# Two transposes of a row sweep moved within their row pair, in a convolution and expert kernel

## The chip, the core and the metric

The kernel runs on one core of a Trainium2 chip. The metric is the device time of one execution in microseconds, the median of several runs. The engines are TensorE (PE, with its weight loads listed as PEld), VectorE (DVE), ScalarE (ACT), GpSimd (POOL) and SyncE (SP), which here only issues DMAs.

## The reference

The input is a tensor of 16 x 64 x 36 x 100 (batch, channel, row, column). It is normalised over channels. Four recurrent sweeps follow: down over the rows, up over the rows, right over the columns, left over the columns. In each, every new row (or column) is itself plus the relu of a 9-tap convolution of the row just made. The input is added to the result. Then every position is a token of 64 channels: it is normalised, a router picks two of eight experts, and the weighted expert outputs are added.

```python
def sweep_fwd(seq, w):
    def step(carry, row):
        new = row + relu(conv1d(carry, w))
        return (new, new)
    _, out = scan(step, seq[0], seq[1:])
    return concatenate([seq[:1], out], axis=0)
...
x = x + conv_ref(ln_c(x), w_d, w_u, w_r, w_l)   # down, up, right, left
t = to_tokens(x)
t = t + ffn_ref(ln_t(t), router_w, router_b, expert_w, expert_b)
```

## The kernel before

**Layout.** The 128 partitions hold 64 channels of even columns and 64 of odd columns. The batch is cut into two groups (g = 0, 1) of eight. act_buf holds all 36 rows. It is also seen as 18 row pairs j, each 1600 elements wide, 800 per row.

**The down sweep** (32 to 240 us) is what the change touches. Before row t of group g can be made, TensorE runs row_step: 15 matmuls of up to 400 columns (five shifts, times three products of rounded and remainder parts). Then VectorE adds relu(psum) to the row in place (line 696), ScalarE rounds it into carry part 0 (line 455), and VectorE makes carry part 1, the remainder (line 699). The two groups alternate, so that one group's row step runs while the other's chain of VectorE and ScalarE work is done.

The unit of the loops is the row pair: down_pair(i, slot) makes rows 2i+1 and 2i+2 in four row steps m = 0 to 3 (m // 2 gives the row, m % 2 the group). TensorE, VectorE and ScalarE each have a down_pair with the same four places; GpSimd and SyncE follow by semaphores. Pairs alternate between slot 0 (tile scratch) and slot 1 (tile spare).

**Row preparation.** The rows of the first two pairs are normalised at the start. The rows of every later pair are normalised token by token beside the sweep. For pair i this is done in two parts, part 0 (7 tiles of 128 tokens, 896 elements) and part 1 (6 tiles, 768 elements, the last one 64 tokens), numbered n = 2i and n = 2i+1:

- SyncE loads the tokens from x_tok when the turn of two pairs earlier has read the slot (s_tt).
- VectorE sums over channels (line 676: part 0 in place m=0, part 1 in m=1).
- ScalarE makes the means (line 408, same places), GpSimd subtracts them (line 307, s_ce), ScalarE squares (line 415: part 0 in m=1, part 1 in m=2).
- VectorE sums the squares (line 683: part 0 in m=2, part 1 in m=3, each behind the add of its place), ScalarE makes the inverse deviation with Ln and Exp (lines 422 and 424: m=2 and m=3), GpSimd multiplies (line 314, s_sc).
- TensorE transposes the tiles into PSUM (turn, line 995); it waits for s_sc of the same n and for s_ev of the turn two before, whose PSUM buffer it takes over. ScalarE copies them to act_buf (evict, line 430, s_ev), where the add of the pair that owns the row waits for them.

Before, TensorE makes the turns of pair i-1 in pair i: part 0 after row step m=0, part 1 after m=2. ScalarE evicts them in the places m=0 and m=2 of pair i. down_pair(HP - 2, 0) at the end has no new tokens to prepare and turns the last ones.

**Around it.** Before pair 1, the front normalises the first eight quarter rows with matmuls (lines 976 and 983) and starts rows 1 and 2. Between pair 1 and pair 2, TensorE makes two small products for the expert weights (lines 1026 and 1027), and VectorE a chain of operations on them (lines 664, and 729 to 743). After the down sweep come the up sweep (line 956 too, to 424 us), the column sweeps (line 1045, 429 to 887 us) and the token stage (lines 1074 to 1123).

Of the kernel before, what the change touches and what calls it, by code (L numbers as in the profile page):

```python
# [6 lines left out]
F32R = mybir.dt.float32r  # L7
# [5 lines left out]
def metaformer_kernel(nc, x, x_tok, x_col, w_d, w_u, w_r, w_l, router_w, router_b, expert_w, expert_b, out):  # L13
# [4 lines left out]
    HP, P, G, W, BG = out.shape  # L18
# [21 lines left out]
    with ctx:  # L40
        def sb(name, shape, dt=F32):
            return ctx.enter_context(nc.sbuf_tensor(name, shape, dt))

        def sem(name):
            return ctx.enter_context(nc.semaphore(name))
# [49 lines left out]
        mean_w = sb("mean_w", [P, P])  # L95
        cl_w = sb("cl_w", [P, HW])
        center_w = sb("center_w", [P, P])
        bias_row = sb("bias_row", [P, E])
        sqt = sb("sqt", [P, 2, TC, 2, C])
        eps_c = sb("eps_c", [P, 3])  # L100
        rank_w = sb("rank_w", [P, NG, E])
        ew = sb("ew", [P, E * C + E])
# [48 lines left out]
        def later(n):  # L151

            return not isinstance(n, int) or n > 0
# [33 lines left out]
        s_wv = sem("s_wv")  # L187
        s_cmean = sem("s_cmean")
        s_em = sem("s_em")
        s_d = sem("s_d")  # L190
        s_sq = sem("s_sq")
        s_v = sem("s_v")
# [205 lines left out]
        def _(act):  # L398
# [4 lines left out]
            def token_means(n, part):  # L403

                act.wait_ge(s_ms, n + 1)
                if later(n - 1):
                    act.wait_ge(s_ce, n - 1)
                act.activation(tmean[part], tsum[part], ACT.Copy, scale=-1.0 / C).then_inc(s_mn, 1)

            def token_squares(n, slot, part):  # L410

                act.wait_ge(s_ce, n + 1)
                if later(n - 1):
                    act.wait_ge(s_sv, n - 1)
                act.activation(squares[part], by_token[slot][part], ACT.Square).then_inc(s_sq3, 1)

            def token_inverse(n, part):

                act.wait_ge(s_sv, n + 1)
                if later(n - 1):  # L420
                    act.wait_ge(s_sc, n - 1)
                act.activation(tln[part], tsq[part], ACT.Ln, bias=eps_c[:, 0:1], scale=1.0 / C).then_inc(s_ln3, 1)
                act.wait_ge(s_ln3, n + 1)
                act.activation(tinv[part], tln[part], ACT.Exp, scale=-0.5).then_inc(s_rs, 1)

            def evict(n, j, part):

                lo, hi = PT[part][0] * P, min(PT[part][1] * P, REG)
                act.wait_ge(s_tt, n + 1)
                act.activation(act_buf[:, :].rearrange("p (j r) -> p j r", j=HP)[:, j, lo:hi], twin[FLIP[part]][:, :, :].rearrange("p b n -> p (b n)")[:, 0:hi - lo],  # L430
                               ACT.Copy).then_inc(s_ev, 1)
# [21 lines left out]
            def down_round(t, g):  # L453
                act.wait_ge(s_new[g], t)
                act.activation(carry[:, 0, g], rows[:, t, g], ACT.Copy).then_inc(s_h[g], 1)  # L455

            def down_pair(i, slot, now=True):

                n = 2 * i
                for m in range(CH):  # L460
                    down_round(2 * i + 1 + m // G, m % G)
                    if m == 0:
                        if now:
                            token_means(n, 0)
                        evict(n - 2, i + 1, 0)
                    elif m == 1:
                        if now:
                            token_means(n + 1, 1)
                            token_squares(n, slot, 0)
                    else:  # L470
                        if now:
                            token_inverse(n + m - 2, m - 2)
                        if m == 2:
                            if now:
                                token_squares(n + 1, slot, 1)
                            evict(n - 1, i + 1, 1)

            square_front(0)
            square_front(1)
# [24 lines left out]
            inv_std_front(7)  # L504
            token_inverse(1, 1)
            down_pair(1, 1)
            act.wait_ge(s_wu, 16)
            act.activation(vw[:, 1, 0], raw_w[:, 1], ACT.Copy).then_inc(s_wh, 1)
            with act.Fori(1, HP // 2 - 1) as i:
                for slot in range(2):  # L510
                    down_pair(2 * i + slot, slot)
            down_pair(HP - 2, 0, now=False)
            for g in range(G):
                down_round(H - 1, g)
# [123 lines left out]
        def _(dve):  # L638
# [19 lines left out]
            nc.vector.tensor_tensor(center_w[:, :], ident[:, :], mean_w[:, :], ALU.subtract).then_inc(s_cst, 1)  # L658

            dve.wait_ge(s_cst, NCST)  # L660

            def low_weights(k):
                dve.wait_ge(s_wh, k + 1)
                nc.vector.tensor_tensor(vw[:, k, 1], raw_w[:, k], vw[:, k, 0].bitcast(F32), ALU.subtract).then_inc(s_wv, 1)
# [281 lines left out]
        def _(pe):  # L946
# [3 lines left out]
            def row_step(t, k, g):  # L950
                acc = banks[CONV[g]]

                def taps(wpart, cpart, first, final):
                    for si, s in enumerate(SHIFTS):
                        lo, hi = max(0, -s) * BG, min(WP, WP - s) * BG
                        last = mm(acc[:, lo:hi], vw[:, k, wpart, si], carry[:, cpart, g, lo + s * BG:hi + s * BG],  # L956
                                  start=first and si == 0, stop=final and si == SH - 1)
                    return last

                pe.wait_ge(s_h[g], t)  # L960
                taps(0, 0, True, False)
                if not isinstance(t, int) or t > 1:
                    taps(1, 0, False, False)
                    pe.wait_ge(s_l[g], t)
                    taps(0, 1, False, True).then_inc(s_mm[g], 1)
                else:
                    pe.wait_ge(s_wv, 1)
                    taps(1, 0, False, False)
                    pe.wait_ge(s_l[g], t)
                    taps(0, 1, False, True).then_inc(s_mm[g], 1)  # L970
# [8 lines left out]
            def variance_front(k):  # L979
                pe.wait_ge(s_sq, k + 1)  # L980
                if k >= 2:
                    pe.wait_ge(s_ln, k - 1)
                mm(banks[VAR0[k % 2]][:, 0:NC], mean_w[:, :], early[:, 0, k % 4],
                   start=True, stop=True).then_inc(s_v, 1)

            def turn(n, slot, part):

                pe.wait_ge(s_sc, n + 1)
                if later(n - 1):
                    pe.wait_ge(s_ev, n - 1)  # L990
                lo, hi = PT[part]
                for p in range(lo, hi):
                    k = TAIL if p == TILES - 1 else TN
                    o = p - lo
                    last = mm(twin[FLIP[part]][:, o // 4, o % 4 * TN:o % 4 * TN + k], by_token[slot][part][0:k, o * P:(o + 1) * P],  # L995
                              ident[0:k, 0:k], start=True, stop=True, is_transpose=True)
                last.then_inc(s_tt, 1)

            def down_pair(i, slot):

                for m in range(CH):
                    row_step(2 * i + 1 + m // G, 0, m % G)
                    if m % G == 0:
                        turn(2 * i - 2 + m // G, 1 - slot, m // G)

            pe.wait_ge(s_cst, NCST)
            center_front(0)
# [13 lines left out]
            center_front(7)  # L1021
            variance_front(7)
            pe.wait_ge(s_xn, 2 + FRONT)
            down_pair(1, 1)
            pe.wait_ge(s_eraw, 6 * 16)
            mm(banks[PREP[0]][:, 0:E * C], mean_w[:, :], ew[:, 0:E * C], start=True, stop=True)
            mm(banks[PREP[1]][:, 0:E], mean_w[:, :], ew[:, E * C:], start=True, stop=True).then_inc(s_cmean, 1)
            with pe.Fori(1, HP // 2 - 1) as i:
                for slot in range(2):
                    down_pair(2 * i + slot, slot)  # L1030
            down_pair(HP - 2, 0)
            for g in range(G):
                row_step(H - 1, 0, g)
            pe.wait_ge(s_wv, 2)
# [201 lines left out]
```

## Time and profile before

| | before |
|---|---|
| median of 3 runs | 1320.25 us (1317.81 to 1320.88) |
| the profiled execution | 1320.88 us |
| its span in the trace | 1319.1 us |
| mean granted TensorE clock | 0.987 |
| TensorE matmuls busy | 1260.3 us, 96% |
| TensorE weight loads busy | 1154.2 us, 88% |
| VectorE, ScalarE, GpSimd busy | 754.0, 563.9, 563.8 us |

How to read it: times are microseconds from the span's start unless marked ns. A timeline row gives start, duration, engine, line of the kernel, operation, the tiles written and read, shapes, a count where several like instructions were merged, and in brackets how long the engine had been idle before and what released it ("issue": nothing that the profile shows). A row of a table of stretches gives the stretch, its length, the busy time of PE, PEld, DVE, ACT and POOL with the number of instructions, the mean granted TensorE clock as a share of 2.4 GHz, the mean busy share of the DMA engines, and GB/s. A row of waits gives who waited for whom, the sum in us, how often, and the longest.

### The profile page before, as it was taken

The page shows a single profiled execution, that of the slowest core. Times are in us where ns is not written, and L with a number is a line of the kernel's source. Part 1 is how long each engine was busy: PE and PEld are TensorE (multiplying, and loading weights), DVE is VectorE, ACT ScalarE, POOL GpSimd, SP SyncE. Part 2 cuts the span into 40 slices and gives each one's busy share as a digit, 9 for nine tenths or more (in the row PEclk, how much of TensorE's full clock was granted, in tenths as well). Part 3 has the DMA queues.
Part 4 walks back from the last instruction along what each step waited for, and adds up shares of the span by engine and source line. Part 5 has one row for each costly group of instructions (what it writes and reads, how often), then busy time and mean ns, then how long its engine had stood idle before and what let it go on. Part 6 is the DMA issues. An engine that isn't in the chain of part 4 may idle for free.

```text
span 1319.1 us, 33694 instructions
## 1 busy us (share of the span) xinstructions
PE 1260.3 (96%) x11564; PEld 1154.2 (88%) x11564; DVE 754.0 (57%) x1629; ACT 563.9 (43%) x1603; POOL 563.8 (43%) x702
## 2 busy tenths in 40 slices
PE   7999999999998999999999999996999999999996
PEld 5999999999998999999999999995777767677775
DVE  4666665555555222222222222227999999999996
ACT  5455555343344222222200000005777777677774
POOL 2355454000000000000044444445898988989896
PEclk9999999999999999999999999997999999999999
DMA  4122222000000000000011222110010101001011
GB/s 158 53 68 75 64 66 82 0 0 0 0 0 0 0 0 0 0 0 0 0 45 67 67 67 65 52 40 0 28 52 26 52 26 51 27 28 50 26 52 51
DMA packets 15532, 47.49 MB, mean 36 GB/s; under 512 B 2928, under 2 KB 3184, under 8 KB 15472
## 3 DMA queue, kind: packets, MB, share of 16 engines
q1 hardware_dynamic: 15328, 46.28, 10.3%
q8 instruction: 47, 0.77, 0.3%
q10 hardware_dynamic: 144, 0.33, 0.1%
q14 instruction: 13, 0.11, 0.0%
HBM read 31.86 MB, written 14.75 MB: 35 GB/s over the span
## 4 chain that ended last, share of the span: by engine, by line
PE 79%; DVE 8%; issue 5%; POOL 3%; ACT 3%; DVEq 0%; DMA 0%; ACTq 0%; POOLq 0%
PE twin L1045 35%; PE twin L956 28%; PE twin L1109 6%; PE twin L1074 4%; PE twin L1123 3%; PE twin L995 2%; POOL x_in L371 2%; PE twin L1090 1%; DVE act_buf L897 1%; POOL scratch L376 1%; DVE spare L888 1%; DVE late L888 1%; DVE parts L832 1%; DVE scratch L888 1%; ACT x_in L565 1%
## 5 line engine op out<-in xcount | busy, mean ns | idle before, releaser
L1045 PE MATMUL twin<-kbuf,late 128*128 128x136 f32 (+2 forms) x3940 | 458.2, 280 | 5.0 <-DVE kbuf L800 5.0
L1045 PEld LDWEIGHTS twin<-kbuf,late 128*128 128x128 f32 x3940 | 458.0, 192 | 5.3 <-DVE kbuf L800 5.3
L956 PE MATMUL twin<-parts 128*128 128x384 f32 (+2 forms) x2070 | 382.2, 344 | 4.0 <-DVE act_buf L669 2.2
L956 PEld LDWEIGHTS twin<-parts 128*128 128x128 f32 x2070 | 369.8, 189 | 7.4 <-DVE act_buf L669 2.9
L327 POOL TENSOR_TENSOR act_buf<-kbuf,x_in 128x144 f32 (+1 forms) x198 | 96.8, 489 | 562.9 <-DVE kbuf L806 562.9
L806 DVE SCALAR_TENSOR_TENSOR kbuf<-twin,act_buf 128x144 f32<-128x144 f32 x394 | 121.4, 308 | 337.2 <-PE twin L1045 337.2
L1109 PE MATMUL twin<-em,parts 64*128 64x512 f32 x1404 | 226.3, 423 | 0.6 <-ACT scratch L601 0.6
L564 ACT ACTIVATE sqt<-twin 128x384 f32<-128x384 f32 (+1 forms) x90 | 40.4, 449 | 266.4 <-PE twin L1074 264.1
L548 ACT ACTIVATE act_buf<-kbuf 128x144 f32 x196 | 63.2, 323 | 167.5 <-DVE kbuf L806 167.5
L1109 PEld LDWEIGHTS twin<-em,parts 64*128 64x128 f32 x1404 | 121.6, 189 | 14.8 <-issue 3.1
L1074 PEld LDWEIGHTS twin<-cl_w,act_buf 64*128 64x128 f32 x936 | 61.3, 191 | 30.0 <-ACT x_in L565 17.2
L696 DVE SCALAR_TENSOR_TENSOR act_buf<-twin,act_buf 128x400 f32 (+1 forms) x70 | 40.2, 574 | 77.0 <-PE twin L956 53.6
L520 ACT ACTIVATE parts<-scratch 128x400 fp32r<-128x400 f32 x68 | 36.6, 538 | 106.7 <-DVE scratch L756 106.7
L1074 PE MATMUL twin<-cl_w,act_buf 64*128 64x72 f32 x936 | 71.9, 282 | 9.8 <-DVE scratch L863 5.4
L455 ACT ACTIVATE parts<-act_buf 128x400 fp32r (+1 forms) x70 | 37.7, 538 | 85.9 <-DVE act_buf L696 85.9
L888 DVE TENSOR_TENSOR scratch<-twin,scratch 128x512 f32<-128x512 f32 (+1 forms) x90 | 71.1, 790 | 2.2 <-PE twin L1109 2.2
L371 POOL TENSOR_TENSOR x_in<-x_in,stat 128x384 f32<-128x384 f32 (+1 forms) x90 | 67.2, 747 | 0.0
L1123 PEld LDWEIGHTS twin<-ident,scratch 64*128 64x128 f32 x1152 | 48.6, 140 | 19.4 <-issue 6.2
L759 DVE TENSOR_TENSOR parts<-scratch,parts 128x400 fp32r<-128x400 f32 x68 | 39.2, 576 | 41.1 <-ACT parts L520 41.1
L357 POOL TENSOR_TENSOR spare<-spare 128x512 f32<-128x512 f32 x45 | 57.3, 1283 | 11.2 <-ACT spare L601 10.3
L1090 PE MATMUL twin<-ident,x_in 128*128 128x128 f32 x234 | 45.1, 294 | 16.0 <-DVE parts L832 10.7
L756 DVE SCALAR_TENSOR_TENSOR scratch<-twin,act_buf 128x400 f32<-128x400 f32 x68 | 39.1, 575 | 36.9 <-PE twin L956 36.4
(119 smaller groups left out, 1586.9 us busy)
## 6 DMA issues: line engine op xcount, KB each, us to landing
x_in<-x_col SPq DMA_DIRECT2D x20, 720.0 KB, 4.1
result<-act_buf SPq DMA_DIRECT2D x36, 400.0 KB, 2.9
scratch<-x_tok SPq DMA_DIRECT2D x8, 448.0 KB, 3.3
spare<-x_tok SPq DMA_DIRECT2D x8, 448.0 KB, 3.3
scratch<-x_tok SPq DMA_DIRECT2D x8, 384.0 KB, 3.1
spare<-x_tok SPq DMA_DIRECT2D x8, 384.0 KB, 3.1
x_in<-x SPq DMA_DIRECT2D x3, 400.0 KB, 5.3
x_in<-x SPq DMA_DIRECT2D x2, 200.0 KB, 4.0
```

The costliest lines, as they stand in the source:

```text
L327: nc.gpsimd.tensor_tensor(cols[:, :, g, w], kbuf[:, g], x_blk[:, slot, i, g], ALU.add).then_inc(s_cb[g], 1)
L357: nc.gpsimd.tensor_tensor(buf[:, 0:4], buf[:, 0:4], buf[:, 4:8], ALU.add).then_inc(s_ps, 1)
L371: nc.gpsimd.tensor_tensor(xn, src[:, :, :, 0:C], inv.to_broadcast([P, k, 2, C]), ALU.mult).then_inc(s_xn2, 1)
L548: act.activation(cols[:, :, g, w], kbuf[:, g], ACT.Copy).then_inc(s_cb[g], 1)
L806: nc.vector.scalar_tensor_tensor(kbuf[:, g], banks[CONV[g]][:, 0:NH].rearrange("p (j b) -> p j b", j=HP), 0.0, cols[:, :, g, w], ALU.max, ...
L888: nc.vector.tensor_tensor(dst, src, scl, ALU.mult).then_inc(s_g, 1)
L956: last = mm(acc[:, lo:hi], vw[:, k, wpart, si], carry[:, cpart, g, lo + s * BG:hi + s * BG], start=first and si == 0, stop=final and si == ...
L1045: last = mm(banks[CONV[g]][:, lo * BG:hi * BG], hw[:, k, si], kbuf[:, g, lo + s:hi + s].rearrange("p j b -> p (j b)"), start=si == 0, stop ...
L1074: last = mm(twin[pair][:, q, HW * i:HW * (i + 1)], flat[half, tile_lo(p):tile_lo(p) + TN], cl_w[half, :], start=True, stop=True)
L1090: last = mm(banks[bank][:, TN * i:TN * (i + 1)], xn_tok[:, TC * c + i, :], ident[:, :], start=True, stop=True, is_transpose=True)
L1109: last = mm(twin[(TILES * slot + p) % 2][:, q, 0:E * C], tok[half, slot, l, span], em[half, b], start=k == 0, stop=k == len(TERMS) - 1)
L1123: last = mm(banks[SUMS[r]][:, col:col + C], stage(slot, p)[half, e], ident[half, half], start=e == 0, stop=e == count - 1, is_transpose=True)
```

## The change

On TensorE, down_pair makes the turn of part 1 of the pair before after row step m=0 (it was after m=2), and the turn of part 0 of its own pair after m=3 (it was after m=0 of the next pair). The turn of part 0 of pair 0 is put ahead of down_pair(1, 1), and the last down_pair makes no turn of its own. On ScalarE, evict of part 1 goes from place m=2 to the end of place m=1. Two tiles mean_r and center_r and a semaphore are added; VectorE copies mean_w and center_w into them after the constants are made, and nothing reads them.

```diff
+        mean_r = sb("mean_r", [P, P], F32R)
+        center_r = sb("center_r", [P, P], F32R)
...
+        s_cr = sem("s_cr")
...
                         if now:
                             token_means(n + 1, 1)
                             token_squares(n, slot, 0)
-                    else:
-                        if now:
-                            token_inverse(n + m - 2, m - 2)
+                        evict(n - 1, i + 1, 1)
+                    elif now:
+                        token_inverse(n + m - 2, m - 2)
                         if m == 2:
-                            if now:
-                                token_squares(n + 1, slot, 1)
-                            evict(n - 1, i + 1, 1)
+                            token_squares(n + 1, slot, 1)
...
             dve.wait_ge(s_cst, NCST)
+            nc.vector.tensor_copy(mean_r[:, :], mean_w[:, :]).then_inc(s_cr, 1)
+            nc.vector.tensor_copy(center_r[:, :], center_w[:, :]).then_inc(s_cr, 1)
...
-            def down_pair(i, slot):
+            def down_pair(i, slot, now=True):
 
                 for m in range(CH):
                     row_step(2 * i + 1 + m // G, 0, m % G)
-                    if m % G == 0:
-                        turn(2 * i - 2 + m // G, 1 - slot, m // G)
+                    if m == 0:
+                        turn(2 * i - 1, 1 - slot, 1)
+                    elif m == 3 and now:
+                        turn(2 * i, slot, 0)
...
             pe.wait_ge(s_xn, 2 + FRONT)
+            turn(0, 0, 0)
             down_pair(1, 1)
...
-            down_pair(HP - 2, 0)
+            down_pair(HP - 2, 0, now=False)
```

## Rows read from the trace of the kernel before

**Rows 1.** The page, span and part 1: busy time by engine.

```profile
span 1319.1 us, 33694 instructions
...
PE 1260.3 (96%) x11564; PEld 1154.2 (88%) x11564; DVE 754.0 (57%) x1629; ACT 563.9 (43%) x1603; POOL 563.8 (43%) x702
```

**Rows 2.** Timeline of TensorE's weight loads, one steady row pair.

```profile
102.59 0.86 PEld L995 LDWEIGHTS twin<-ident,spare 128*128 128x128 f32 x7
103.42 5.32 PEld L956 LDWEIGHTS twin<-parts 128*128 128x128 f32 x30
108.72 0.64 PEld L995 LDWEIGHTS twin<-ident,spare 128*128 128x128 f32 x5
...
109.73 5.28 PEld L956 LDWEIGHTS twin<-parts 128*128 128x128 f32 x30
115.01 0.86 PEld L995 LDWEIGHTS twin<-ident,scratch 128*128 128x128 f32 x7
```

**Rows 3.** Busy time by stretch: 13 row pairs, then two shorter stretches.

```profile
65.41:226.59 161.18, 161.18 (x950) 157.24 (x950) 103.13 (x156) 86.92 (x182) 82.61 (x53) 1.00 0.24 73
...
54.97:59.12 4.15, 4.15 (x15) 4.15 (x15) 2.82 (x5) 2.67 (x5) 3.41 (x2) 0.59 0.02 4
885.00:892.00 7.00, 4.86 (x67) 4.55 (x66) 1.72 (x4) 2.28 (x7) 2.31 (x6) 1.00 0.00 0
```

**Rows 4.** Waits from 65.41 to 226.59, the only one of TensorE.

```profile
PEld twin L995 <- issue: 2.2, 13, 0.2
```

**Rows 5.** Timeline of VectorE, ScalarE and GpSimd in the same pair.

```profile
106.58 0.57 DVE L696 SCALAR_TENSOR_TENSOR act_buf<-twin,act_buf 128x400 f32 x1 [1.46 <-PE twin L956]
...
108.16 0.94 ACT L415 ACTIVATE squares<-scratch 128x896 f32<-128x896 f32 x1
...
109.27 0.57 DVE L696 SCALAR_TENSOR_TENSOR act_buf<-twin,act_buf 128x400 f32 x1 [0.78 <-PE twin L956]
...
109.76 1.08 DVE L683 TENSOR_REDUCE tnum<-squares 128x14 f32<-128x896 f32 x1
109.97 0.54 ACT L455 ACTIVATE parts<-act_buf 128x400 fp32r x1 [0.87 <-DVE act_buf L696]
...
111.21 0.22 ACT L424 ACTIVATE tnum<-tnum 128x14 f32<-128x14 f32 x1
...
111.50 1.69 POOL L314 TENSOR_TENSOR scratch<-scratch,tnum 128x896 f32<-128x896 f32 x1 [1.68 <-ACT tnum L424]
112.07 0.74 ACT L430 ACTIVATE act_buf<-twin 128x704 f32 x1
...
114.98 1.48 POOL L314 TENSOR_TENSOR scratch<-scratch,tnum 128x768 f32<-128x768 f32 x1 [1.78 <-ACT tnum L424]
```

**Rows 6.** Timeline at 892 us, where TensorE waits for GpSimd.

```profile
892.20 0.83 POOL L371 TENSOR_TENSOR x_in<-x_in,stat 128x384 f32<-128x384 f32 x1
...
893.08 0.31 PEld L1090 LDWEIGHTS twin<-ident,x_in 128*128 128x128 f32 x3 [1.32 <-POOL x_in L371]
```

**Rows 7.** Timeline of VectorE at the start of the kernel.

```profile
1.78 0.29 DVE L658 TENSOR_TENSOR center_w<-ident,mean_w 128x128 f32<-128x128 f32 x1
...
5.82 0.83 DVE L664 TENSOR_TENSOR parts<-scratch,parts 128x640 fp32r<-128x640 f32 x1 [3.75 <-ACT parts L440]
```

**Rows 8.** Timeline of TensorE's weight loads, end of pair 1 and pair 2.

```profile
45.69 0.36 PEld L1026 LDWEIGHTS twin<-ew,mean_w 128*128 128x128 f32 x2
...
46.83 2.62 PEld L956 LDWEIGHTS twin<-parts 128*128 128x128 f32 x15
...
54.97 4.16 PEld L956 LDWEIGHTS twin<-parts 128*128 128x128 f32 x15 [2.07 <-ACT parts L455]
...
60.13 5.29 PEld L956 LDWEIGHTS twin<-parts 128*128 128x128 f32 x30
```

**Rows 9.** Timeline of VectorE, first add of pair 2.

```profile
53.69 0.57 DVE L696 SCALAR_TENSOR_TENSOR act_buf<-twin,act_buf 128x400 f32 x1
```

**Rows 10.** Timeline of the weight loads after the column stage.

```profile
888.73 3.03 PEld L1074 LDWEIGHTS twin<-cl_w,act_buf 64*128 64x128 f32 x52 [2.21 <-issue]
```

## The prediction

> **What bounds the kernel now.** I read the page's first part, then the stage that the change touches (the down sweep, 32 to 240 us), in this order: TensorE's weight loads in order of time, the waits, and all engines around one row pair. On the page TensorE is busy 96% of the span [rows 1]. The weight loads of one steady pair [rows 2] are the skeleton of everything below. Loads are used because each matmul here has one and they issue back to back. The x7 group at 102.59 is the turn of part 0, the x30 at 103.42 are two row steps of 15, the x5 group at 108.72 opens the turn of part 1 (6 transposes), the x30 at 109.73 are two more row steps, and at 115.01 the next part 0 begins. So a pair takes 115.01 - 102.59 = 12.42 us; 13 pairs take 161.18 us, in which TensorE is busy all of the time at full clock [rows 3]. In that stretch TensorE's only listed wait is 2.2 us of issue in 13 places [rows 4]: it never waits for another engine. Any wait put into this stage therefore lengthens the kernel one for one, and no saving elsewhere in the stage can pay it back.
>
> **What is moved.** The 32 turns stay 32 and transpose the same tiles. Two things about them change. (a) The turn of part 1 of pair i-1 goes from after row step m=2 to after m=0 of pair i. Its tokens were scaled during the end of pair i-1, so I must check only that they are ready. (b) The turn of part 0 of pair i was made after m=0 of pair i+1; it is now made after m=3 of pair i, one row step and one turn earlier. It waits for s_sc, that is for GpSimd's scaling of those very tokens (line 314), which ends a chain that row step m=2 starts.
>
> **That chain, from the trace** [rows 5]. Let E2 be where TensorE is done issuing row step m=2, which before is where the turn of part 1 begins, 108.72. VectorE's add (L696) of m=2 starts at 109.27. VectorE runs in order, so the sum of squares of part 0 (L683, 1.08 us) comes behind it at 109.76, although ScalarE's squares, which began at 108.16 and took 0.94, were there at 109.10. Then ScalarE's Ln and Exp (Exp starts 111.21), then GpSimd's scaling from 111.50 for 1.69 us, to 113.19. That is E2 + 4.47 us. Before, the turn that reads it came at 115.01, 1.82 us after it was ready. This slack hides the chain now, and the change spends it.
>
> After the change only row step m=3 stands between E2 and that turn: 5.28 / 2 = 2.64 us [rows 2]. One correction: the add of m=2 follows its row step by 109.27 - 108.72 = 0.55 where a turn follows, but m=1, where a row step follows, has 106.58 - (103.42 + 5.32/2) = 0.50; so the chain is 0.04 shorter. One addition: TensorE resumes 893.08 - (892.20 + 0.83) = 0.05 us after a GpSimd operation that it waits for [rows 6]. The new wait is 4.47 - 0.04 + 0.05 - 2.64 = **1.84 us per pair**. I bound it by 1.75 (no latency, 0.04 more off) and 1.95 (both corrections the other way). Even if the sum of squares did not queue behind the add (109.76 back to 109.10), 1.84 - 0.66 = 1.18 us would be left.
>
> Who stands behind it: the 7 transposes (0.82 us, from 102.59 to 103.42), then the s_h wait and all 15 matmuls of the next pair's m=0, and through them VectorE's add, ScalarE's rounding and every later row step. Nothing else can run on TensorE, since it takes its matmuls in program order. The wait can't shorten itself either: the chain counts from E2, and E2 moves with TensorE.
>
> **Part 1.** Before, its scaling starts at 114.98, which is 2.61 us after the end of row step m=3 (109.73 + 2.64), and takes 1.48 [rows 5]. Now m=3 ends at E2 + 2.64, so the scaling is over near E2 + 6.7. The turn now comes at E2 + 2.64 + 1.84 + 0.82 + 2.65 = E2 + 7.95. No wait. Cost nothing, cover 1.2 us.
>
> **ScalarE's evict of part 1** (0.74 us, 112.07) goes from m=2 to m=1, behind the squares of part 0, which end at 109.10; it would end near 109.84. With the row step 0.04 earlier the next rounding (L455) is wanted at 109.93, so it fits by 0.1 us. If it did not fit, ScalarE would still have the idle time between L455's end (109.97 + 0.54 = 110.51) and the Exp chain, which waits for L683's end at 110.84. Cost nothing; without that cover at most 0.74 per pair. In return ScalarE is free at m=3, whose add now comes 1.0 us earlier relative to E2. No consumer on TensorE needs it that early, so it brings nothing.
>
> **SyncE's loads** of later tokens wait for the turns and start earlier for both parts; they take nothing from TensorE. **The two copies** to mean_r and center_r feed nothing. They stand on VectorE after the constants (the 128x128 subtraction there took 0.29 us) and ahead of L664, which starts at 5.82 after 3.75 us of idling [rows 7]. Two operations of about 0.3 us lie wholly in that idle time. Cost nothing, 0.6 us if uncovered.
>
> **The first pairs.** The turn of part 0 of pair 0 now stands before pair 1 in place of after its m=0, so it only changes places with a row step. Pair 1 then gets its new 1.84 us wait, but there it is absorbed. Before, TensorE started row step m=2 of pair 2 at 54.97 after 2.07 us of idling [rows 8], because VectorE was working through the expert-weight operations and made the add for m=0 only at 53.69 [rows 9]. The new order: m=3 of pair 1 ends at 45.69, turn at 47.53 to 48.35, the two preparation products (46.83 - 45.69 = 1.14) to 49.49, m=0 (2.62) to 52.11, turn of part 1 (1.01) to 53.12, m=1 (2.65) to 55.77. The carry of m=0 is there at 54.97, so m=2 runs from 55.77 to 58.41 and m=3 starts there; before it started at 60.13. That is 1.72 us gained, made of the idle time and of the half-clock row step behind it (4.16 in place of 2.64).
>
> **Sum.** Waits in pairs 2 to 15: 14 x 1.84 = 25.8. Less 1.7 from the first pairs: **+24.1 us**. The later stages keep their order. Against the profiled execution, 1320.88 us with a span of 1319.1, this gives 1345.0 (span 1343.2); the median of the runs, 1320.25, is 0.6 lower, so I predict 1344.5. With the bounds of the wait: 14 x 1.75 - 3 = +21.5 to 14 x 1.95 - 0 = +27.3, so 1341.5 to 1348.
>
> **The clock.** What a 1.8 us wait does to TensorE's clock, two rows of this trace answer differently. After the 2.07 us at 52.93 the next 4.15 us ran at a granted mean of 0.59, so part of it at 1.2 GHz, and the row step took 4.16 in place of 2.64, 1.5 us lost [rows 8, 3]. But TensorE's loads were also idle for 2.21 us before 888.73, and the clock stayed at 1.00 through the stretch 885 to 892 [rows 10, 3]. My wait is shorter than both, and dense row steps stand on either side. I take full clock as likelier.
>
> **Rivals.** (1) The clock falls in some or all of the new waits. Each time costs another 1.5 us. Half of 14 gives +10.5: 1355; all of them +21: 1365.5. For it speaks the 52.93 row, against it the 885 row and the shorter wait. The Trainium skill has the rule on this side ("TensorE: Matmul & The Clock Gate", section "A second HAM failure mode: psum-queue depth-cycling"): short idles between groups of matmuls can make the clock swing between its levels, and the time goes in re-warming. By that rule each of the 14 waits could bring a cold restart.
> (2) The other side: the scaling is ready when TensorE arrives, and only the first-pair gain is left, at most 2.07 + 1.5 = 3.6 us: 1316.7 to 1318.5. This decides only if the wait per pair is under 1.72 / 14 = 0.12 us, so 1.7 us of the chain E2 + 4.47 would have to vanish; nothing in the rows is removed from it.
> (3) The evict does not fit and pushes the chain by up to its 0.74 us: 14 more times 0.3 to 0.74, giving 1349 to 1355. The 0.1 us margin is thin, but the idle time behind it covers the first 0.3.
> (4) The chain is partly shorter than read (0.66 less, as above): 14 x 1.18 - 1.7 = +14.8, 1335.
>
> **How the numbers follow.** Forecast 0.62, rival 1 0.26, rival 3 0.05, rival 4 0.03, rival 2 0.04. 1344.5 is the likeliest. The range goes from 1341 to 1357, the upper end taking in the clock falling in about half of the waits and rival 3; below it lie rivals 2 and 4, above it the clock falling nearly always. The half-clock stretches at the later stage borders can shift by a row step's worth either way (1.5 us), which lies inside. About 0.3% (4 us) is what a measurement of this kernel can tell from no change. Rival 2 alone gives no slowdown, and at its best it just misses that bound: faster 0.01, same 0.04, slower 0.95.
>
> **What would show it.** In the changed trace the weight loads of a pair take 14.2 to 14.3 us, and the wait list has a new entry, the turn's x7 loads waiting for GpSimd's scaling (L314 before, the line moves with the diff), 14 or 15 times and about 1.8 us each. The granted clock in the stage stays 1.00 (rival 1: it does not, and row steps behind the wait take about 4 us). The x5 turn has no wait. The first long idle (2.07 before 54.97) is gone. The stage ends some 24 us later, and the up sweep, column and token stages take what they took. I am wrong if the x7 loads don't wait, or if another engine's instruction takes their place.

## The result and the profile after

| | before | after |
|---|---|---|
| median | 1319.72 us (4 runs) | 1343.25 us (4 runs, 1342.75 to 1344.64) |
| ratio after / before | | 1.0181, 95% interval 1.0164 to 1.0199 |
| span of the profiled execution | 1319.1 us | 1342.3 us |
| mean granted TensorE clock | 0.987 | 0.986 |

The change made the kernel 1.8% slower, 23.5 us. The prediction said 1344.5, which is 1.2 us above the measured median.

The weight loads of one steady pair after the change, to set beside [rows 2] (the turn is line 998 now, the row step line 959):

```profile
106.65 0.75 PEld L998 LDWEIGHTS twin<-ident,spare 128*128 128x128 f32 x7 [1.90 <-issue]
...
109.98 0.64 PEld L998 LDWEIGHTS twin<-ident,spare 128*128 128x128 f32 x5
...
110.99 7.96 PEld L959 LDWEIGHTS twin<-parts 128*128 128x128 f32 x45
```

The x7 turn of part 0 has an idle time of 1.90 us ahead of it that was not there. The x5 turn of part 1 has none. The three row steps m=1 to m=3 now stand in one block of 45. The load's releaser is printed as "issue"; the matmul of the same turn names the real one, in the timeline of the next pair:

```profile
116.81 0.57 DVE L699 SCALAR_TENSOR_TENSOR act_buf<-twin,act_buf 128x400 f32 x1 [0.76 <-PE twin L959]
117.31 1.07 DVE L686 TENSOR_REDUCE tnum<-squares 128x14 f32<-128x896 f32 x1
117.51 0.54 ACT L458 ACTIVATE parts<-act_buf 128x400 fp32r x1 [0.20 <-DVE act_buf L699]
...
118.75 0.21 ACT L427 ACTIVATE tnum<-tnum 128x14 f32<-128x14 f32 x1
...
119.04 1.69 POOL L317 TENSOR_TENSOR scratch<-scratch,tnum 128x896 f32<-128x896 f32 x1 [1.65 <-ACT tnum L427]
...
120.86 0.98 PE L998 MATMUL twin<-ident,scratch 128*128 128x128 f32 x7 [1.60 <-POOL scratch L317]
```

This is the chain of [rows 5]: add of m=2, sum of squares, Exp, scaling. Row step m=2 ends at 110.99 + 7.96 x 2 / 3 = 116.30, the scaling at 120.73, 4.43 us later. The waits of the stage (60 to 260 us) have the new entries at the side of TensorE, where [rows 4] had 2.2 us of issue alone:

```profile
PEld twin L998 <- issue: 29.0, 28, 1.9
...
PE twin L998 <- POOL scratch L317: 11.2, 7, 1.6
PE twin L998 <- POOL spare L317: 11.2, 7, 1.6
```

Fourteen waits. The table of stretches shows the clock over all but the last 0.65 us of the thirteen pairs between the first and the last of them, to compare with the first row of [rows 3]:

```profile
64.04:248.00 183.96, 163.89 (x949) 156.31 (x949) 102.46 (x157) 86.33 (x182) 81.96 (x52) 1.00 0.21 64
```

At full clock all along, TensorE is busy 163.89 us of 183.96. The first and last x7 turns are these:

```profile
64.04 0.75 PEld L998 LDWEIGHTS twin<-ident,scratch 128*128 128x128 f32 x7 [1.90 <-issue]
...
248.65 0.75 PEld L998 LDWEIGHTS twin<-ident,spare 128*128 128x128 f32 x7 [1.90 <-issue]
```

So a pair takes (248.65 - 64.04) / 13 = 14.20 us in place of 161.18 / 13 = 12.40. The 23.2 us between the spans are 14 x 1.80 = 25.2 in these pairs, less 1.5 in pairs 1 and 2, plus 0.9 at the start, less 1.4 behind the stage. The last two were not tested by a run of their own, and the traces show where they lie. At the start, TensorE's weight loads reach their full speed later in this execution (from 10.26 us on, against 8.04 before). The same is so in the trace of no_copies (10.52), so the two added copies are not the reason. Of the 1.4 us, 0.9 lie in the column sweeps, whose first 10 us have a granted clock of 0.80 against 0.71 before.

The first pairs, for [rows 8]:

```profile
48.75 0.75 PEld L998 LDWEIGHTS twin<-ident,spare 128*128 128x128 f32 x7 [2.16 <-POOL spare L317]
...
54.18 7.96 PEld L959 LDWEIGHTS twin<-parts 128*128 128x128 f32 x45
```

The idle time of 2.07 us in pair 2 and the half-clock row step behind it are gone, and the wait in pair 1 is 2.16 us.

### The profile page after: what moved, and what is told of

It is laid out like the page before. It is cut to its first block, busy times and chain, and to the rows that moved or that the text cites. A ratio compares the mean times of both kernels' runs of the same rounds, so it can differ in the third digit from the quotient of the medians.

```text
span 1342.3 us, 33681 instructions
## 1 busy us (share of the span) xinstructions
PE 1264.3 (94%) x11564; PEld 1152.8 (86%) x11564; DVE 753.9 (56%) x1631; ACT 563.6 (42%) x1603; POOL 562.8 (42%) x702
## 4 chain that ended last, share of the span: by engine, by line
PE 77%; DVE 9%; issue 5%; POOL 5%; ACT 3%; DVEq 0%; DMA 0%; POOLq 0%; ACTq 0%
PE twin L1051 34%; PE twin L959 25%; PE twin L1115 6%; PE twin L1080 5%; PE twin L1129 4%; PE twin L998 2%; POOL x_in L374 1%; DVE tnum L686 1%; POOL spare L317 1%; DVE spare L891 1%; DVE act_buf L900 1%; POOL scratch L317 1%; PE twin L1096 1%; DVE parts L835 1%; DVE scratch L891 1%
## 5 line engine op out<-in xcount | busy, mean ns | idle before, releaser
L458 ACT ACTIVATE parts<-act_buf 128x400 fp32r (+1 forms) x70 | 37.6, 537 | 109.4 <-DVE act_buf L699 109.4
```

## The experiments

Each run was timed against the kernel before on the same chip.

| run | median us | before beside it | ratio, 95% interval |
|---|---|---|---|
| turns_m0_m1 | 1319.11 | 1319.61 | 0.9994 (0.9985 to 1.0003) |
| only_part0_moved | 1330.95 | 1319.61 | 1.0086 (1.0071 to 1.0102) |
| sum_ahead_of_add | 1363.43 | 1319.61 | 1.0333 (1.0317 to 1.0349) |
| evict_back | 1343.50 | 1319.61 | 1.0184 (1.0168 to 1.0199) |
| sum_and_inverse_ahead | 1342.35 | 1318.68 | 1.0179 (1.0163 to 1.0194) |
| longer_wait | 1374.70 | 1318.68 | 1.0418 (1.0402 to 1.0434) |
| no_copies | 1342.89 | 1318.68 | 1.0181 (1.0166 to 1.0197) |
| prep_in_last_pair | 1315.88 | 1318.68 | 0.9980 (0.9971 to 0.9989) |
| part1_after_m1 | 1323.35 | 1319.23 | 1.0033 (1.0020 to 1.0046) |
| wait_between | 1356.87 (1 run) | 1319.23 | |
| change_and_prep | 1342.68 | 1319.70 | 1.0175 (1.0158 to 1.0192) |

### Is it the early turn of part 0?

**turns_m0_m1**, against the changed kernel:

```diff
-                    if m == 0:
-                        turn(2 * i - 1, 1 - slot, 1)
-                    elif m == 3 and now:
-                        turn(2 * i, slot, 0)
+                    if m < 2:
+                        turn(2 * i - 2 + m, 1 - slot, m)
...
-            turn(0, 0, 0)
```

> The changed kernel, but the turn of part 0 goes back to where it was (after m=0 of the next pair) and the turn of part 1 comes after m=1 (before: m=2). ScalarE's early evict stays. Theory of the chain (the wait for GpSimd's scaling of part 0 is the whole loss): no wait on the turns, pair period 12.4 us, and the 2.07 us of idling in pair 2 is partly filled by the turn of part 1, so 1317.5 to 1319.5 us against 1320. Rival (the earlier evict on ScalarE, or having turn 1 early, costs): the period stays clearly over 12.4 us and the time over 1325.

The loss is gone. Its weight loads have no wait on a turn, and a pair takes 89.82 - 77.39 = 12.43 us:

```profile
77.39 0.86 PEld L998 LDWEIGHTS twin<-ident,spare 128*128 128x128 f32 x7
...
89.82 0.86 PEld L998 LDWEIGHTS twin<-ident,scratch 128*128 128x128 f32 x7
```

The time is that of the kernel before. The gain that I allowed for in pair 2 is there in the trace: the idle time is 1.65 us in place of 2.07, no half-clock row step follows, and the pair takes 15.1 us in place of 17.1. It does not show in the medians, which differ by 0.5 us with an interval from 2.0 us less to 0.4 us more. The earlier evict and a turn of part 1 that comes one row step earlier cost nothing. The change has that turn two row steps earlier; there its own trace, with no idle time ahead of the x5 load, is the evidence.

**only_part0_moved**, against the kernel before (with the front turn and the `now` argument as in the change):

```diff
-                    if m % G == 0:
-                        turn(2 * i - 2 + m // G, 1 - slot, m // G)
+                    if m == 2:
+                        turn(2 * i - 1, 1 - slot, 1)
+                    elif m == 3 and now:
+                        turn(2 * i, slot, 0)
```

> The kernel before, with the turn of part 0 alone moved to the end of its own pair (after m=3); the turn of part 1 stays after m=2, its evict too. Chain theory: the chain still takes 4.47 us from the end of m=2, but now a turn (1.01 us) and a row step (2.64) stand before the turn that waits, so the net loss falls from 1.8 to about 0.8 us a pair: 14 x 0.8 - 1.5 = +9.7, some 1330 us, with waits of about 0.9 us on the x7 loads. Rival (the loss is a fixed cost of turning within the pair, whatever stands between): the loss stays at 1.8 us a pair, 1343 us.

11.3 us slower, where 10 were expected. Half the loss comes back when one turn (1.01 us) is put between row step m=2 and the turn that waits:

```profile
76.78 0.75 PEld L995 LDWEIGHTS twin<-ident,spare 128*128 128x128 f32 x7 [0.97 <-ACT act_buf L430]
```

The wait is 0.97 us against 1.90. The load names ScalarE's line, whose semaphore the turn waits for too; the matmuls, in this run's list of waits, name GpSimd:

```profile
PE twin L995 <- POOL spare L314: 4.6, 7, 0.7
PE twin L995 <- POOL scratch L314: 4.6, 7, 0.7
```

Of the two GpSimd is the later: its scaling ends at 76.66, and ScalarE's evict had ended at 76.27. So the loss is no fixed price of turning within the pair. It is the chain's length less what TensorE has to do meanwhile.

**evict_back**, on ScalarE against the changed kernel:

```diff
-                        evict(n - 1, i + 1, 1)
...
                         if m == 2:
                             token_squares(n + 1, slot, 1)
+                            evict(n - 1, i + 1, 1)
```

> The changed kernel, with ScalarE's evict of part 1 back in place m=2, so only TensorE's order differs from before. Chain theory: ScalarE is not on the path, the time is that of the changed kernel within 1 us (1343), the wait of the turn 1.9 us. Rival (the moved evict squeezes ScalarE and is part of the loss): the time falls by several us, towards 1335.

1343.5 us, the time of the changed kernel; the place of the evict on ScalarE has no part in the loss.

**no_copies** takes out the two tiles, the semaphore and the two lines

```diff
-            nc.vector.tensor_copy(mean_r[:, :], mean_w[:, :]).then_inc(s_cr, 1)
-            nc.vector.tensor_copy(center_r[:, :], center_w[:, :]).then_inc(s_cr, 1)
```

> The changed kernel without the two tiles, the semaphore and the two copies on VectorE. Theory: they lie in idle time, the same time as the changed kernel within 1 us (1343). Rival (they delay the start): about 0.5 us less, which these rounds could hardly tell.

Same time, 1342.89. In the changed kernel's trace the two casts take 0.23 and 0.22 us at 2.10 and 2.24, and VectorE is idle for 2.84 us behind them.

### What sets the chain's length?

**sum_ahead_of_add**, on VectorE against the changed kernel:

```diff
             def down_step(t, g, between, ahead=None):
                 row = rows[:, t, g]
+                if ahead:
+                    ahead()
                 dve.wait_ge(s_mm[g], t)
...
+                    def ahead():
+                        if now and m == 2:
+                            square_sums_front(n, 0)
```

> The changed kernel, with VectorE's sum of squares of part 0 put ahead of the add of m=2 in place of behind it. Chain theory: the chain gets shorter by the 0.66 us for which the squares lay ready, so 1.13 us a pair net and 14 x 1.13 - 1.5 = +14.3: 1334 to 1335 us. The add of m=2 comes about 0.9 us later and has slack for it. Rival (the add's delay reaches TensorE, or GpSimd is the limit and not the chain that starts it): no shorter wait, 1343 us or more.

This missed by 29 us and on the other side. The timeline of one pair:

```profile
108.44 1.09 DVE L686 TENSOR_REDUCE tnum<-squares 128x14 f32<-128x896 f32 x1 [0.69 <-issue]
109.44 0.56 DVE L701 SCALAR_TENSOR_TENSOR act_buf<-twin,act_buf 128x400 f32 x1
110.13 0.54 ACT L458 ACTIVATE parts<-act_buf 128x400 fp32r x1 [1.13 <-DVE act_buf L701]
110.57 0.29 ACT L425 ACTIVATE tnum<-tnum,eps_c 128x14 f32<-128x14 f32 x1
...
111.19 1.69 POOL L317 TENSOR_TENSOR spare<-spare,tnum 128x896 f32<-128x896 f32 x1 [2.12 <-ACT tnum L427]
...
113.00 0.74 PEld L1003 LDWEIGHTS twin<-ident,spare 128*128 128x128 f32 x7 [2.37 <-issue]
...
113.72 4.17 PEld L964 LDWEIGHTS twin<-parts 128*128 128x128 f32 x15
```

The sum does come earlier (0.46 us after the end of m=2, which is 102.68 + 7.95 x 2 / 3 = 107.98, in place of 1.0). But the add now waits for it, and ScalarE's rounding (L458) waits for the add, and ScalarE runs its Ln behind the rounding. The scaling starts 3.21 us after the end of m=2, in place of 2.74. The wait grew to 2.37 us, which is 14 x 0.47 = 6.6 us. The rest is in the last row: the row step behind the wait took 4.17 us. Eight of the 14 waits in steady pairs are followed by such a row step, and behind the one in pair 1 the work runs at half clock too, 9 x 1.55 = 14. Together 1343 + 6.6 + 14 = 1364, and 1363.4 was measured.

**sum_and_inverse_ahead** also puts ScalarE's part ahead:

```diff
                 for m in range(CH):
+                    if m == 2 and now:
+                        token_inverse(n, 0)
                     down_round(2 * i + 1 + m // G, m % G)
```

> The changed kernel, with VectorE's sum of squares of part 0 ahead of the add of m=2 and, new against the last such run, ScalarE's Ln and Exp for part 0 ahead of its rounding of m=2. Theory (program order on ScalarE is what lengthened the chain to a 2.37 us wait when only the sum was moved): GpSimd starts scaling about 2.15 us after the end of m=2 in place of 2.73, the wait of the turn is 1.3 to 1.4 us in place of 1.90, the clock stays full, 14 x 1.2 - 1.5 = +15: 1334 to 1336 us. Rival (having the sum ahead is itself what costs, by the late add): 1343 us or more.

The wait fell to the 1.37 us expected (1.75 in pair 2), so ScalarE's order was the cause, but the time stayed at 1342.35. The timeline:

```profile
118.47 1.69 POOL L317 TENSOR_TENSOR scratch<-scratch,tnum 128x896 f32<-128x896 f32 x1 [1.11 <-ACT tnum L427]
...
118.98 1.61 DVE L707 TENSOR_TENSOR parts<-act_buf,parts 128x400 fp32r<-128x400 f32 x1 [0.70 <-ACT parts L458]
120.28 0.74 PEld L1006 LDWEIGHTS twin<-ident,scratch 128*128 128x128 f32 x7 [1.37 <-issue]
...
120.52 0.56 DVE L704 SCALAR_TENSOR_TENSOR act_buf<-twin,act_buf 128x400 f32 x1
...
122.60 1.48 POOL L317 TENSOR_TENSOR scratch<-scratch,tnum 128x768 f32<-128x768 f32 x1 [2.44 <-ACT tnum L427]
...
124.20 0.53 PEld L1006 LDWEIGHTS twin<-ident,scratch 128*128 128x128 f32 x5 [0.59 <-issue]
```

VectorE's remainder (L707), 0.56 us elsewhere, took 1.61 because GpSimd's scaling had begun 0.51 us before it; it ended 0.43 us after the scaling did. The add of m=3 came late by that, with it the whole chain of part 1, and the turn of part 1 now waits 0.59 us. The Trainium skill has the rule for this ("SBUF — State Buffer", section "SBUF: two separate sides"): VectorE and GpSimd share one pair of ports under an exclusive lock, and a VectorE operation with two SBUF inputs waits for a GpSimd operation that began first. The trace agrees: the remainder that starts behind the scaling is the one that is stretched. Operations with one SBUF input are not: in the changed kernel, the add at 119.48 (0.57 us) and the sum at 119.97 (0.94 us) start while GpSimd scales (119.04 to 120.73) and take what they take elsewhere.

**part1_after_m1** then moves the turn of part 1 behind m=1 (`if m == 0` becomes `if m == 1`).

> The last kernel with sum and inverse ahead, and the turn of part 1 after m=1 in place of after m=0. There, the first wait had shrunk to 1.37 us as expected, but a second one of 0.59 us stood before the turn of part 1, whose scaling came later. Theory (that second wait is all that ate the gain): it vanishes, the period is 12.42 + 1.37 - 0.11 = 13.7 us, 14 x 1.26 - 1.5 = +16: 1335 to 1336 us. Rival (the loss has another part, not seen as a wait): 1340 us or more.

1323.35 us, 12 us better than expected. The second wait is gone as the theory said, and the first fell too:

```profile
101.51 0.75 PEld L1006 LDWEIGHTS twin<-ident,spare 128*128 128x128 f32 x7 [0.42 <-issue]
...
114.23 0.75 PEld L1006 LDWEIGHTS twin<-ident,scratch 128*128 128x128 f32 x7 [0.44 <-issue]
```

I had overlooked that with the sum ahead of the add the chain no longer starts with row step m=2 but with m=1, whose place ends in the squares. The two traces show it. The sum starts 3.12 us after the end of m=1 in sum_and_inverse_ahead (110.95 + 7.96 / 3 = 113.60) and 3.16 us after it here (107.50):

```profile
110.95 7.96 PEld L967 LDWEIGHTS twin<-parts 128*128 128x128 f32 x45
...
116.72 1.09 DVE L689 TENSOR_REDUCE tnum<-squares 128x14 f32<-128x896 f32 x1 [0.70 <-issue]
```

```profile
107.50 0.64 PEld L1006 LDWEIGHTS twin<-ident,spare 128*128 128x128 f32 x5
...
110.66 1.09 DVE L689 TENSOR_REDUCE tnum<-squares 128x14 f32<-128x896 f32 x1 [0.70 <-issue]
```

The turn put between m=1 and m=2 therefore stands inside the chain's time and takes 1.0 us off the wait: 1.37 - 1.01 = 0.36, 0.42 to 0.44 measured. A pair takes 12.72 us; 14 x 0.3 = 4.2, measured 4.1. That sum leaves out two terms which nearly cancel, the longer wait in pair 2 (1.75 us) and the 1.5 us gained in the first pairs.

### What does a longer wait cost?

**longer_wait** and **wait_between** add one GpSimd operation ahead of the scaling of part 0 in the changed kernel, on 448 and on 96 elements; its result is not used.

```diff
                 pool.wait_ge(s_rs, n + 1)
+                if part == 0:
+                    nc.gpsimd.tensor_tensor(pad[:, :], squares[0][:, 0:448], squares[0][:, 0:448], ALU.add)
```

> The changed kernel, with one more GpSimd operation on 448 elements of a pad tile ahead of the scaling of part 0 (about 0.9 us, its result unused), so the wait grows from 1.9 to 2.8 us and nothing else changes. Theory (the granted clock depends on how long TensorE waits: none of the 15 waits of 1.90 us let it fall, 9 of 15 of 2.37 us did): the period grows by 0.9 us (14 x 0.9 = 13) and the clock falls in 9 to 15 of the waits at 1.5 us each: 1370 to 1379 us. Rival (the falls of the clock in the earlier run came from something else, such as the late add): only the 0.9 us a pair, 1356 us.

> The changed kernel with a GpSimd operation on 96 elements ahead of the scaling of part 0, about 0.2 us, so the wait lies between the 1.90 us at which the clock never fell and the 2.37 us at which it fell in 9 of 15. If the length of the wait alone moves the share of falls steadily, some 3 to 6 of 15 waits of 2.1 us are followed by a half-clock row step, and the time is 1343 + 3 + 5 to 9 = 1351 to 1355 us; if there is a sharp onset above this wait, none, 1346 us.

Three of the runs' rows, each the stretch from 60 to 262 us: wait_between, sum_ahead_of_add, longer_wait. The third number from the end is the granted clock.

```profile
60.00:262.00 202.00, 175.42 (x974) 167.50 (x973) 108.05 (x162) 90.93 (x191) 90.06 (x69) 0.96 0.19 58
```

```profile
60.00:262.00 202.00, 175.20 (x945) 167.59 (x944) 103.32 (x156) 85.12 (x181) 82.53 (x52) 0.93 0.19 58
```

```profile
60.00:262.00 202.00, 172.19 (x907) 165.10 (x907) 106.64 (x150) 82.99 (x174) 92.74 (x62) 0.92 0.19 59
```

| wait in steady pairs | row steps at half clock behind it |
|---|---|
| 1.90 us (the changed kernel) | 0 of 14 |
| 2.21 us (wait_between) | 5 of 14 |
| 2.37 us (sum_ahead_of_add) | 8 of 14 |
| 2.80 us (longer_wait) | 11 of 14 |

The length of the wait does not decide alone. Waits of one length are followed by either clock within one run, and outside the steady pairs the order is broken: before, the clock fell behind an idle time of 2.07 us in pair 2, and in wait_between it stayed at 1.00 (47 to 65 us) through this one in pair 1:

```profile
49.50 0.75 PEld L1001 LDWEIGHTS twin<-ident,spare 128*128 128x128 f32 x7 [2.47 <-POOL spare L320]
```

What else decides was not tested, and the counts are of one execution each. Both times follow from these counts. longer_wait: 1343 + 14 x 0.9 + 12 x 1.55 = 1374 (pair 1 has a fall too), measured 1374.7. wait_between: 1343 + 14 x 0.31 + 5 x 1.55 = 1355, measured 1356.9 in one run, which is 1.9 above the bound I gave. Without a fall of the clock they would be 1356 and 1347.

### The idle time in pair 2, and a version that beats both

**prep_in_last_pair** starts from the kernel before. The VectorE operations of lines 726 to 743 are cut into five functions that run between the adds and the remainders of the last pair, and of row 35:

```diff
-            low_weights(1)
-            dve.wait_ge(s_cmean, 1)
...
-            nc.vector.tensor_tensor(em[:, 1], ew[:, 0:E * C], em[:, 0].bitcast(F32), ALU.subtract).then_inc(s_em, 1)
...
-            down_pair(HP - 2, 0, 0, now=False)
+            down_pair(HP - 2, 0, 0, now=False, rest=[prep0, prep1, prep2, prep3])
...
-                down_step(H - 1, g, lambda: None)
+                down_step(H - 1, g, prep4 if g == 0 else lambda: None)
```

> The kernel before, with VectorE's chain for the expert weights and the low parts of the up sweep's weights moved from between pairs 1 and 2 into the last pair of the down sweep, where VectorE has no token sums to make. Theory (the 2.07 us idling of TensorE in pair 2 and the half-clock row step behind it come from that chain): both vanish, 2.1 + 1.5 = 3.6 us less, 1316 us against 1319.6; at least 2 us less. Rival (the operations only move the delay: the adds of the last pair come late for TensorE): the same time as before.

2.8 us faster (ratio 0.9980), where 3.6 were expected and at least 2. Row steps m=1 and m=2 of pair 2, between which TensorE stood idle before, are one block, and m=3 starts at 56.88:

```profile
50.59 5.29 PEld L968 LDWEIGHTS twin<-parts 128*128 128x128 f32 x30
...
56.88 5.28 PEld L968 LDWEIGHTS twin<-parts 128*128 128x128 f32 x30
```

From the end of pair 1 to the end of pair 2 the trace has 13.5 us in place of 17.1, which is the 3.6 expected; the medians show 2.8, with an interval from 1.5 to 3.8.

**change_and_prep** puts the same move into the changed kernel.

> The changed kernel together with the moved expert-weight chain of VectorE (the version that took 2.8 us off the kernel before). Theory (in the changed kernel the first pair's wait was already absorbed by the idle time that this chain caused, so the two gains are one): nothing is gained over the changed kernel, all 15 waits now count: 1316 + 15 x 1.79 = 1342.8 us, within 1 us of 1343. Rival (the gains are separate): 1343 - 2.8 = 1340.2 us or less.

1342.68: nothing gained over the changed kernel. So the idle time in pair 2 had hidden the first of the 15 waits, and 1315.9 + 15 x 1.79 = 1342.7.

## Why the prediction was right, and where it was not

- **The new wait on s_sc is the loss.** Right in mechanism and place. The wait was put at 1.84 us of load time and measured 1.90. The chain had its forecast length, 4.43 us; the term that was too small is the 0.05 us from the end of the scaling to the first load, which took 0.13 (120.73 to 120.86). In the other direction, the turn behind a wait occupies 0.71 us (120.86 to 121.57) in place of 0.82, which the sum did not have, so the net loss per pair is 1.80. The two errors partly cancel, and that the total came so close is in part luck. Shown by turns_m0_m1 (no early turn, no loss) and only_part0_moved (one turn more in between, half the loss).
- **TensorE gives nothing back.** Right: in the stage there was no other wait to fill, and 14 waits came through at full price.
- **Part 1, ScalarE's evict, the copies cost nothing.** Right: the evict and the copies by evict_back and no_copies, part 1 by the changed kernel's trace. There its scaling ends 6.8 us after the end of row step m=2 and its turn comes 7.9 us after it, against 6.7 and 7.95 forecast. The evict fits by little: it ends at 116.57 + 0.74 = 117.31, and the rounding starts at 117.51. Rival 3 falls, and evict_back shows it.
- **The first pairs gain 1.7 us.** Measured 1.5: from the end of pair 1 to the end of pair 2, 62.14 - 46.59 = 15.55 after against 62.77 - 45.69 = 17.08 before. The wait in pair 1 is 2.16 us, more than in the steady pairs. That it is absorbed by VectorE's expert-weight chain was argued then and is shown by change_and_prep.
- **The clock (rival 1).** Right that it stays full, but for a reason that I only guessed: the two rows of before disagreed. longer_wait and its kin show how near it was. A wait 0.3 us longer loses the clock in 5 of 14 cases. The row of 885 to 892 us was also weaker evidence than it looked, as further idle times follow it: the granted clock is 1.00 up to 894, 0.81 from 894 to 896 and 0.50 from 896 to 900. The prediction cites the Trainium skill ("TensorE: Matmul & The Clock Gate", section "A second HAM failure mode: psum-queue depth-cycling") for a clock that swings between its levels when TensorE is idle for short times between groups of matmuls. The waits of 1.90 us did not bring this out (0 of 14); those of 2.21, 2.37 and 2.80 us did, in part of the cases.
- **Rival 4 did not occur, and its price was read too simply.** The prediction said that without the queueing behind the add the wait would be 1.18 us. With only the sum moved it was 2.37, since the add and ScalarE's rounding then stand ahead of ScalarE's Ln. With ScalarE's part moved too it was 1.37.
- **Rival 2, no wait**, at 4%, needed 1.7 us off the chain. Even part1_after_m1, which reorders three engines, is still 4.1 us slower than before.

## What to carry to other kernels

When TensorE is the only bound and a piece of its work is moved ahead, ask at which instruction its input's chain starts, add the chain's durations from one steady period, and subtract what stands between on TensorE; the rest is lost once per period. Slack that looks unused (1.82 us here) may be the cover of a chain through several engines. Before you shorten such a chain on one engine, look at what stands ahead of its next link: here, moving VectorE's sum alone put the add and ScalarE's rounding in its way and made the wait longer.

## What the runs showed of the hardware

- With dense matmuls on both sides, TensorE's granted clock stayed at 2.4 GHz through all 14 waits of 1.90 us and fell to 1.2 GHz behind 5, 8 and 11 of 14 waits of 2.21, 2.37 and 2.80 us, in one traced execution each. In most cases the row step behind it took 4.17 us in place of 2.62; in the others the turn ahead of it took a part of the loss. From 1.90 to 2.80 us, a wait of 0.9 us more cost 2.2 us per pair. The length did not decide alone: a wait of 2.47 us in pair 1 kept the full clock, and one of 2.07 us in pair 2 of the kernel before lost it.
- VectorE's subtraction of two SBUF operands took 1.61 us in place of 0.56 when a GpSimd operation on SBUF had begun 0.51 us before it.
- A wait shows on the weight load and on the matmul with different releasers: here the loads name "issue" or a ScalarE line, the matmuls the GpSimd operation that came last.
